# Deformable convolution and linear attention on eight images: the attention layer split into two parts, its output stage placed among the next image's first tiles

### Which function is being tuned?

```python
# layer 0: deformable 3x3 convolution
x = x + _L0_conv_ref(_gn(x), w_off, b_off, w_conv)
# layer 1: linear attention, 4 heads of 32, 4 memory keys and values
def _L1_conv_ref(x, g1, mem_kv, w_qkv, w_out, b_out, g2):
    xn = _rms_norm(x, g1)                          # over the channels
    q, k, v = split(einsum('oc,bchw->bohw', w_qkv, xn))
    k, v = concat(mem_k, k), concat(mem_v, v)      # along the pixels
    q = softmax(q, over the 32 channels of a head) * scale
    k = softmax(k, over all pixels and memory)
    context = einsum('bhdn,bhen->bhde', k, v)
    out = einsum('bhde,bhdn->bhen', context, q)
    o = einsum('oc,bchw->bohw', w_out, out) + b_out
    return _rms_norm(o, g2)                        # over the channels
x = x + _L1_conv_ref(_gn(x), ...)
```

### Which lines change?

Layer 1 is split into two parts. In the first, each chunk's squares, their sums and inverse norms, its projections, the maxima of its queries and the running maximum of the keys are done chunk by chunk in one loop. In the second come all exponentials: per chunk the query softmax with its transposition, and the key exponential with the context matmuls. Queries are kept in place (q_soft) instead of in two buffers. The output stage is cut into 16 units of 256 pixels: four steps run at the start of the next image's tile stage, and one goes with each of its first tile steps; for the last image all run by themselves. The stores and loads of x move into the tile steps as well, and the front of the next image starts later (statistics at step 17, gap 5, first chunk at 60). The diff, cut to its core, in the order constants, SyncE, VectorE, ScalarE, TensorE (removed lines are in the listing above):

```diff
 NC = HW // CH
 RC = CH // W
+
+UP = 256
+NU = HW // UP
+AHEAD = 4
 EPS = 1e-5
 XW = (RC + 2) * W
 
 Plan = namedtuple("Plan", "stats gap at space")
-INLINE, ALONE = Plan(3, 6, 54, 16), Plan(0, 1, 14, 7)
+INLINE, ALONE = Plan(17, 5, 60, 16), Plan(0, 1, 14, 7)
...
-                if g == (0 if c < 2 else plan.stats + plan.gap * (c - 2) + 1):
+                if g == (max(0, plan.stats - 4) if c < 2 else plan.stats + plan.gap * (c - 2) + 1):
...
+                if i > 0:
+                    for c in range(NC):
+                        if g == max(0, 2 * c + 3 - AHEAD):
+                            output(i - 1, i - 1, c)
+                        if g == max(5, 2 * NJ * c - 8):
+                            sp.wait_ge(s(f"y_out{c}"), i * 16)
+                            load(i, c)
...
+        def output_step(i, n):
+
+            if n < NU:
+                at = i * NU + n
+                cs = slice(2 * (n % 8), 2 * (n % 8) + 2)
+                ocn.at(at * O_STEPS)
+                dve.wait_ge(s("o_sqrt"), at + 1 + 2)
+                ocn.inc(nc.vector.tensor_scalar(c1[:, 4, cs], c1[:, 3, cs], 1e-12 / float(C) ** 0.5, None, ALU.max))
+                ocn.wait()
+                ocn.inc(nc.vector.reciprocal(c1[:, 5, cs], c1[:, 4, cs]))
+                ocn.wait()
+                if n >= 2:
+                    dve.wait_ge(s("o_turned"), at - 1)
+                for t in range(2):
+                    ins = nc.vector.tensor_scalar(odiag[n % 2][:, t * P:(t + 1) * P], ident32[:, :],
+                                                  c1[:, 5, cs.start + t:cs.start + t + 1], None, ALU.mult)
+                ins.then_inc(s("odiag_ready"), 1)
+            if n >= 1:
+                m, at = n - 1, i * NU + n - 1
+                dve.wait_ge(s("o_turned"), at + 1)
+                for h in range(NH):
+                    v = x[:, h, m * UP:(m + 1) * UP]
+                    ins = nc.vector.scalar_tensor_tensor(v, bank[BANK_T][:, h * UP:(h + 1) * UP], g2[:, h:h + 1], v,
+                                                         ALU.mult, ALU.add)
+                ins.then_inc(s("y_ready"), 1)
...
+            if i > 0:
+                for n in range(AHEAD):
+                    output_step(i - 1, n)
...
                 sampled_low(i * (NM * NJ) + g, par, j)
+                if i > 0 and AHEAD + g <= NU:
+                    output_step(i - 1, AHEAD + g)
...
+            def normalized(n):
+
+                if n >= 2:
+                    dve.wait_ge(s("qkv_tile"), i * NB + 4 * (n - 1))
                 for h in range(NH):
+                    ins = nc.vector.tensor_scalar(an[n % 2][:, h, :], x[:, h, n * CH:(n + 1) * CH], gst[1][:, 9, h:h + 1],
                                                   gst[1][:, 10, h:h + 1], ALU.mult, ALU.add)
                 ins.then_inc(s("an_ready"), 1)
 
+            def summed(n):
+
+                u = n % 2
+                dve.wait_ge(s(f"sq_ready{u}"), i * (NC // 2) + n // 2 + 1 + OPEN)
+                nc.vector.tensor_tensor(sq[u][:, 0, :], sq[u][:, 0, :], sq[u][:, 1, :], ALU.add).then_inc(s("sq_added"), 1)
+
+            def inverse_norm(n):
+
+                cs = slice(4 * n, 4 * n + 4)
+                od.at(i * OD_STEPS + 1 + n)
+                dve.wait_ge(s("norm_sqrt"), i * NC + n + 1)
+                od.inc(nc.vector.tensor_scalar(c1[:, 1, cs], c1[:, 0, cs], 1e-12, None, ALU.max))
+                od.wait()
+                nc.vector.reciprocal(c1[:, 2, cs], c1[:, 1, cs]).then_inc(s("rnorm"), 1)
...
+            def maxima(n):
+
+                mx, at = c2[:, 3 * (n % 2), :], i * NC + n
+                qd.at(i * (4 * NC) + 2 * n)
                 dve.wait_ge(s("tile_copied"), i * NB + 4 * n + 4)
+                if n >= 2:
+                    dve.wait_ge(s("q_shifted"), at - 1)
+                qd.inc(nc.vector.tensor_reduce(mx, query(n), X, ALU.max))
                 qd.wait()
+                nc.vector.tensor_tensor(query(n), query(n), wide(mx), ALU.subtract).then_inc(s("q_shifted"), 1)
                 kx = kmx.rearrange("p (t d) -> p t d", t=4)
                 qd.inc(nc.vector.tensor_tensor(kx, kx, kv[:, 4 * n:4 * n + 4, 0:HID], ALU.max))
+
+            normalized(0)
+            summed(0)
+            inverse_norm(0)
+            for n in range(NC):
+                if n + 1 < NC:
+                    normalized(n + 1)
+                    summed(n + 1)
+                    inverse_norm(n + 1)
+                maxima(n)
...
+            def softened(n):
+
+                u, at = n % 2, i * NC + n
+                sm, rs = c2[:, 3 * u + 1, :], c2[:, 3 * u + 2, :]
+                qd.at(i * (4 * NC) + 2 * NC + 2 * n)
                 dve.wait_ge(s("q_exp"), at + 1)
+                if n >= 2:
+                    dve.wait_ge(s("q_ready"), at - 1)
+                qd.inc(nc.vector.tensor_reduce(sm, query(n), X, ALU.add))
                 qd.wait()
                 qd.inc(nc.vector.reciprocal(rs, sm))
                 qd.wait()
+                nc.vector.tensor_tensor(query(n), query(n), wide(rs), ALU.mult).then_inc(s("q_ready"), 1)
+
+            qd.at(i * (4 * NC) + 2 * NC)
+            qd.wait()
             kd.at(i * 4)
             nc.vector.tensor_reduce(kred, kmx.rearrange("p (t d) -> p d t", t=4), X, ALU.max).then_inc(s("kred_ready"), 1)
+            softened(0)
...
+            softened(1)
...
+            for n in range(NC):
+                u = n % 2
+                dve.wait_ge(s(f"ek_ready{u}"), i * (NC // 2) + n // 2 + OPEN)
+                nc.vector.tensor_tensor(ekx[u].rearrange("p (t d) -> p t d", t=4), kv[:, 4 * n:4 * n + 4, 0:HID],
+                                        kmb.rearrange("p (o d) -> p o d", o=1).to_broadcast([P, 4, HID]),
+                                        ALU.subtract).then_inc(s("k_shifted"), 1)
+                if n + 2 < NC:
+                    softened(n + 2)
...
+        def output_unit(i, n):
+
+            at = i * NU + n
+            cs = slice(2 * (n % 8), 2 * (n % 8) + 2)
+            act.wait_ge(s("o_psum"), at + 1)
+            act.wait_ge(s("o_sqrt"), at - 2 + 1 + 2)
+            for t in range(2):
+                ins = nc.scalar.activation(sq[n % 2][:, t, 0:C], bank[BANK_U[n % 2]][:, t * C:(t + 1) * C], ACT.Square,
+                                           accum_out=c1[:, 6, cs.start + t:cs.start + t + 1])
+            ins.then_inc(s("o_squared"), 1)
+            act.wait_ge(s("o_squared"), at + 1)
+            nc.scalar.activation(c1[:, 3, cs], c1[:, 6, cs], ACT.Sqrt, scale=1.0 / C).then_inc(s("o_sqrt"), 1)
+            if n >= 3:
+                act.wait_ge(s("o_turned"), at - 2)
+            nc.scalar.activation(ow[n % 3], bank[BANK_U[n % 2]][:, :], ACT.Copy).then_inc(s("o_copied"), 1)
+
...
+            def squares(n):
+
+                u = n % 2
+                act.wait_ge(s(f"sq_used{u}"), i * (NC // 2) + n // 2 + OPEN)
+                for h in range(NH):
+                    ins = nc.scalar.activation(sq[u][:, h, :], x[:, h, n * CH:(n + 1) * CH], ACT.Square,
+                                               bias=gst[1][:, 10, h:h + 1], scale=gst[1][:, 9, h:h + 1])
+                ins.then_inc(s(f"sq_ready{u}"), 1)
+
+            def root(n):
+
+                act.wait_ge(s(f"sq_used{n % 2}"), i * (NC // 2) + n // 2 + 1 + OPEN)
+                nc.scalar.activation(c1[:, 0, 4 * n:4 * n + 4], bank[6 + n % 2][:, 0:4], ACT.Sqrt).then_inc(s("norm_sqrt"), 1)
+
+            squares(0)
+            root(0)
+            for n in range(NC):
+                if n + 1 < NC:
+                    squares(n + 1)
+                act.wait_ge(s("rnorm"), i * NC + n + 1)
+                for t in range(4):
+                    ti = 4 * n + t
+                    act.wait_ge(s("qkv_tile"), i * NB + ti + 1)
+                    nc.scalar.activation(q_soft[:, ti * HID:(ti + 1) * HID], bank[t][:, 0:HID], ACT.Copy,
+                                         scale=c1[:, 2, ti:ti + 1])
+                    nc.scalar.activation(kv[:, ti, 0:2 * HID], bank[t][:, HID:3 * HID], ACT.Copy,
+                                         scale=c1[:, 2, ti:ti + 1]).then_inc(s("tile_copied"), 1)
+                    if t == 1 and n + 1 < NC:
+                        root(n + 1)
+
...
+            def q_exponential(n):
+
+                act.wait_ge(s("q_shifted"), i * NC + n + 1)
+                v = q_soft[:, n * CH:(n + 1) * CH]
+                nc.scalar.activation(v, v, ACT.Exp).then_inc(s("q_exp"), 1)
+
+            q_exponential(0)
+            q_exponential(1)
+            act.wait_ge(s("kdiag_ready"), i + 1)
+            nc.scalar.activation(ekm[:, 0:MEM], memk[:, :], ACT.Exp, bias=c2[:, 6, 3:4]).then_inc(s("ekm_ready"), 1)
+            for n in range(NC):
+                u = n % 2
+                act.wait_ge(s("k_shifted"), i * NC + n + 1)
+                act.wait_ge(s(f"ctx_done{u}"), i * (NC // 2) + n // 2 + OPEN)
+                nc.scalar.activation(ek[u], ekx[u], ACT.Exp).then_inc(s(f"ek_ready{u}"), 1)
```

(204 more changed lines are left out.)

31 lines of the change are left out of this document (2 added, 29 removed).

### Where does the old version spend its time?

One profiled execution on the slowest core, in us unless ns is written; L12 is line 12 of the kernel. 1 busy time (PEld: TensorE's weight loads), 2 busy tenths in 40 slices (PEclk: granted clock), 3 DMA queues, 4 the chain that ended last, 5 costly groups with the idle time before them and its releaser, 6 DMA issues. The chain is left out here.

```text
span 4312.4 us, 86153 instructions
## 1 busy us (share of the span) xinstructions
PE 3822.6 (89%) x35313; PEld 3201.3 (74%) x35313; DVE 2996.6 (69%) x5937; ACT 2333.6 (54%) x4865; POOL 11.8 (0%) x21
## 2 busy tenths in 40 slices
PE   2699987999879998899988998889988999889988
PEld 1387766888678886788768887677876888769986
DVE  5777755777567775677757776677756777566756
ACT  0455555555555554555455554555545555455545
POOL 0000000000000000000000000000000000000000
PEclk8799988999899998999979999899988999899989
DMA  4333213332043320533205331153212432122211
GB/s 128 135 122 101 88 33 119 119 99 85 22 143 111 96 85 8 162 109 99 73 2 184 95 99 62 43 160 102 89 49 86 130 98 93 35 94 81 82 45 40
DMA packets 318651, 388.65 MB, mean 90 GB/s; under 512 B 20398, under 2 KB 251310, under 8 KB 317966
## 3 DMA queue, kind: packets, MB, share of 16 engines
q1 hardware_dynamic: 318250, 383.07, 28.0%
HBM read 314.11 MB, written 68.88 MB: 89 GB/s over the span
## 5 line engine op out<-in xcount | busy, mean ns | idle before, releaser
L1349 PE MATMUL bank<-work,wt 128*128 128x256 f16 x13824 | 1724.3, 272 | 37.7 <-DVE x L771 36.8
L1349 PEld LDWEIGHTS bank<-work,wt 128*128 128x128 f16 x13824 | 1325.6, 97 | 176.3 <-issue 30.2
L764 DVE TENSOR_TENSOR work<-bank,work 128x360 f16<-128x360 f32 (+1 forms) x1536 | 846.2, 553 | 259.7 <-ACT work L1068 248.5
L1372 PE MATMUL bank<-work 128*128 128x180 f16 (+1 forms) x9216 | 1006.8, 247 | 12.8 <-issue 10.9
L1068 ACT ACTIVATE work<-bank 128x360 f16<-128x360 f32 (+1 forms) x1536 | 747.8, 488 | 429.9 <-PE bank L1372 398.6
L1372 PEld LDWEIGHTS bank<-work 128*128 128x128 f16 x9216 | 785.6, 98 | 56.1 <-issue 27.0
L1054 ACT ACTIVATE work<-work 128x512 f16<-128x512 f32 (+1 forms) x640 | 375.5, 587 | 463.7 <-DVE work L741 463.5
L741 DVE SCALAR_TENSOR_TENSOR work<-work,bank 128x512 f32<-128x512 f32 (+1 forms) x640 | 402.4, 629 | 311.6 <-ACT work L1047 294.7
L1047 ACT ACTIVATE work<-bank,small 128x512 f32<-128x512 f32 (+1 forms) x640 | 409.9, 641 | 374.4 <-PE bank L1326 313.4
L749 DVE SCALAR_TENSOR_TENSOR work<-work 128x512 f16<-128x512 f32 (+1 forms) x640 | 406.5, 635 | 72.4 <-ACT work L1054 68.3
L1482 PE MATMUL bank<-wqkvt,work 128*128 128x384 f32 x1024 | 359.1, 507 | 3.0 <-ACT c L1147 3.0
(11 more groups left out here) (162 smaller groups left out, 3362.2 us busy)
## 6 DMA issues: line engine op xcount, KB each, us to landing
work<-xt_scratch SPq DMA_DIRECT2D x1536, 128.0 KB
work<-in_x_dram SPq DMA_DIRECT2D x64, 512.0 KB, 3.9
xt_scratch<-work SPq DMA_DIRECT2D x128, 256.0 KB, 3.3
x<-in_x_dram SPq DMA_DIRECT2D x64, 512.0 KB, 5.1
out_dram<-x SPq DMA_DIRECT2D x64, 512.0 KB, 3.3
work<-in_x_dram SPq DMA_DIRECT2D x48, 640.0 KB, 4.2
work<-in_x_dram SPq DMA_DIRECT2D x16, 576.0 KB, 4.7
x<-in_L_conv_w_conv_dram SPq DMA_DIRECT2D x1, 2304.0 KB, 11.1
```

Source lines behind the costliest of these rows:

```text
L764: nc.vector.tensor_tensor(lo, src, hi, ALU.subtract).then_inc(s("s_lo"), 1)
L1349: ins = mm(bank[BANK_O][:, oh * MP:(oh + 1) * MP].rearrange("p (u n) -> p u n", u=MB), wt[:, k * NH + half, a, oh * P:(oh + 1) * P], S[par ...
L1372: ins = mm(dst, xt[:, u, t, a * C + h * P:a * C + (h + 1) * P], src, start=h == 0 and (a, b) == (0, 0), stop=(a, b) == PASSES[-1], skip_gr ...
```

### How fast was the old version?

| what | value |
|---|---|
| median of three runs | 4304.91 us |
| profiled execution, its own time | 4314.23 us |
| span of the profile | 4312.4 us |
| busy in the span: TensorE (PE) / VectorE (DVE) / ScalarE (ACT) | 3822.6 (89%) / 2996.6 (69%) / 2333.6 us (54%) |
| granted TensorE clock, mean | 0.942 |
| output weights (L1519) of the first and of the last image begin at | 680.4 / 4271.9 us |
| end of the first image's tile stage | 584.4 us |
| its norms: first square (ACT L1143) to first projection (PE L1482) | 591.9 to 611.2 us |
| its projections, to the last query transposition of chunk 6 | 611.2 to 658.2 us |
| its maximum of keys to output weights ready | 663.3 to 682 us |
| its output stage, to the first tile of the next image | 682 to 718.5 us |
| next image's first macro tile, to its first convolution matmul | 718.5 to 744.2 us |
| ACT copies of a tile's query and of its keys and values (L1163, L1165), together | 0.75 us |

### Did it help?

The kernel now needs 4.7% more time.

The kernel after takes 4517.49 us (median of four runs, 4516.33 to 4517.87) against 4307.65 us beside it: a ratio of 1.0474, 95% interval 1.0457 to 1.0490. It is 210 us slower.

The account below looks back on a forecast made before the run. The prediction put the change in the stretch between two images, where engines wait for each other, with the tiles TensorE's. Eight times 20, less 28, plus 8 made about 140 us more: 4440 us, range 4330 to 4520.

Parts of the forecast that it names:

- both rings: In layer 1, engines waiting for each other: about 8.5 us per projection chunk, and about 4.3 us six times after the key maxima.
- second half: From the key maxima to the output weights: 18.6 us before, estimated 39, so 20 us lost per image.
- first half: Layer 1 up to the key maxima: about 20 us per image saved before the projections, given back over seven chunks.
- norm phase: Before the projections: four steps of 4.2 us and its start go, saving about 20 us per image.
- ring in the projections: VectorE and TensorE wait on each other: about 8.5 us where a chunk took 5.6, giving back 20 us over seven chunks.
- tile stage: The tiles are TensorE's work and hardly change; no time was added for them.
- Output stage and first macro tile: Between images: 36 us, then some 26, become nearly 58 when interleaved; 4 us won, seven times.
- last output stage: After the last image: sixteen small units without tiles cost about 8 us more than eight large ones.

### Why the prediction had the direction and the mechanism right, and the size too small

I had forecast 4440 us, 4330 to 4520, slower with a chance of 0.80; it became 4517.49 us, 2.5 us inside the upper end. The main cause is the one forecast: splitting layer 1 put its work into an order in which the engines wait for each other in rings, that is, each waits in every chunk for an engine that waits for it. With the maxima moved behind the next squares' sum and the query exponentials ahead of the key exponentials, and nothing else, the kernel took 4273.82 us, 244 less, and 0.9% less than the kernel before. So the change with both rings open is worth about 37 us of gain (4311.03 us beside it for the kernel before); the two orders cost that and the 210 us.

- *The second half (from the maximum of all keys to the output weights) loses 20 us per image, since VectorE and ScalarE take turns.* Right. Rounds of 4.3 us were forecast and rounds of 4.00 us measured, six per image, with VectorE idle 1.70 us in each. The half took 18.9 us longer. With the query exponentials taken ahead the rounds shrank to 2.2 us and the kernel to 4409.86 us.
- *The first half gains 20 us per image, as the norm phase (squares and their sums, ahead of the first projection) goes, and a ring in the projections gives them back.* The ring was right, its balance was not; this is the term that failed. The norm phase saved 15.3 us and not 20 (19.3 to 4.0), since the first chunk's norms still come first. The projections cost 23.6 us and not 20 (46.7 to 70.3). Behind them 1.7 us were saved that I had not counted. So the first half lost 6.5 us per image, 52 in all, where I had put zero. I had one round of the ring at 8.5 us, from rows at full clock. At full clock it took 8.1, but in four of six rounds the granted clock was 0.82 or 0.83 and most of these took 9.7 or 9.8: TensorE's own part of the ring, the projections between two sums, then took 7.10 us instead of 5.41. With the maxima alone moved later, chunks took 6.69 us at a granted clock of 1.00, and the kernel 4381.05 us.
- *The tile stage hardly changes.* Wrong by 6.3 us in each of six images and 3 us in the first, 40 in all. The front of the next image (its norms and offsets, worked on among the tiles) now starts at step 60 instead of 54, and its steps meet the macro tiles of 12 steps at other places. With the start put back to 54, and the statistics one step closer together, the macro tiles took 366.8 us again, as before, and the kernel 4464.55 us. The prediction had no term for the new plan of the front.
- *Output stage and first macro tile gain 4 us together, seven times, and the last output stage loses 8.* The right direction: 58.2 us became 51.0, 7.2 gained, and the last one went from 39.7 to 49.5.

By terms, over all images: the first half +52 (forecast 0), the second +151 (160), the tiles +40 (0), output among tiles -50 (-28), the last output +10 (+8). Had the first half and the tiles been sized right, the sum would have been 232 us, against 203 us measured between the two spans; the rest is mostly the output stage, which gained more than I gave it. That the time still fell into the range has luck in it: 92 us were missing in two terms, and two others came out 31 us better than forecast.

The Trainium skill, "PSUM — Partial Sum Buffer", section "Engine vs sequencer instructions", says that ScalarE's and VectorE's queues are strict FIFO. This case agrees: VectorE's sum of squares, for which TensorE waited, stood behind three passes for maxima that nobody waited for yet and began at 620.76 us, although its own inputs were there at 619.28; placed ahead of them it cut TensorE's wait from 1.80 to 0.37 us. The Trainium skill's "Perfetto Trace Analysis", section "Matmul Optimizations", asks for matmuls back to back in batches because TensorE's power follows its use. This case shows the clock and not the power, and agrees in that: with 1.4 to 1.8 us of idle time in every chunk the granted clock was 0.82 or 0.83 in four chunks of six, with 0.37 us it was 1.00 in all six.

### What carries over to other kernels?

When a loop spreads over three engines that run in program order, write down for each engine what it executes between receiving and releasing, and go round once: if the path returns to the same engine one chunk later, the loop takes the sum of the path and not the busiest engine's time. In a trace such a ring shows as idle time that returns in every round on each engine of it (1.70 us on VectorE and 2.37 on ScalarE in rounds of 4.00 here), with no engine full. The returning idle time alone is no sign: with the ring of the first half open TensorE still waited 0.37 us in every chunk, but it was busy 6.3 of 6.7 us. A ring opens by moving work that nobody waits for yet behind what others wait for, or by running one producer further ahead, as with two small reorderings here that were worth 244 us. A phase that is moved among other work also shifts everything planned around it: check the stages that only got a new starting step.

### What did the runs show that I had not expected?

- The lower clock alternated within one loop: in the first image, of six chunks of the same work, two took 8.0 and 8.1 us at a granted clock of 1.00 and four took 9.7 or 9.8 us at 0.82 or 0.83, TensorE being idle 1.7 or 1.8 us in each. The other seven images show the same two and four.
- In the second half the clock did not matter to the rounds while the ring held: 12 us at a granted clock of 0.93 and the next 12 us at 0.50 both held three rounds of 4.00 us, though a transposition group took 0.66 us in the one and 1.12 in the other.
- Starting the next image's front six steps earlier, with the statistics one step closer together, was worth 53 us, a quarter as much as the whole measured change, while TensorE's convolution was busy for the same 215.5 us.
